# VectorE adds the exponentials of two key tiles before the matmuls with ones

**Profiler page.** The page is one execution under the profiler, slowest core; times in us unless marked ns, Lnnn a source line. Parts: engine busy times, 40 slices in busy tenths (PEclk is TensorE's granted clock), DMA queues, the critical chain, the costliest instruction groups (busy, mean ns, idle before and its releaser), DMA issues.

```text
span 1796.1 us, 25638 instructions; the slowest of 8 cores (1778.2 to 1796.1 us)
## 1 busy us (share of the span) xinstructions
PE 1712.9 (95%) x8456; PEld 752.1 (42%) x8456; DVE 743.3 (41%) x1028; ACT 639.4 (36%) x1043; POOL 219.8 (12%) x326
## 2 busy tenths in 40 slices
PE   5999999999999999999999999999599989999995
PEld 2333333444444444444444444444234434444443
DVE  0134334226355343434434344343254645453374
ACT  0167777655312333333333333333143123131122
POOL 4000100009541000000000000000000000001000
PEclk9999999999999999999999999999899999999998
DMA  9625550637466566555666556554544654826515
GB/s 143 96 44 95 97 97 1 192 41 126 96 143 113 108 112 116 93 100 107 115 119 133 99 111 115 109 100 85 110 123 74 129 115 85 187 55 120 116 35 193
DMA packets 84750, 190.70 MB, mean 106 GB/s; under 512 B 11024, under 2 KB 44432, under 8 KB 82864
## 3 DMA queue, kind: packets, MB, share of 16 engines
q0 software_dynamic: 39696, 128.22, 41.6%
q1 hardware_dynamic: 44640, 57.17, 11.0%
q10 hardware_dynamic: 288, 3.67, 1.0%
HBM read 280.94 MB, written 29.36 MB: 173 GB/s over the span
## 4 chain that ended last, share of the span: by engine, by line
PE 86%; DMA 7%; issue 2%; ACT 2%; DVE 1%; POOL 1%; SPq 0%; ACTq 0%; DVEq 0%; POOLq 0%
PE ps L624 51%; PE ps L450 11%; PE ps L807 6%; DMA wgroup<-wd 3%; PE ps L615 2%; PE ps L599 2%; PE ps L463 2%; PE ps L479 2%; DMA wkv<-wkv 2%; PE ps L692 2%; PE ps L482 2%; PE ps L584 2%; DMA zscratch<-zt 1%; PE ps L506 1%; PE ps L498 1%
## 5 line engine op out<-in xcount | busy, mean ns | idle before, releaser
L624 PE MATMUL ps<-tsum,wsum 128*128 128x512 bf16 x1392 | 305.2, 379 | 0.0
L624 PE MATMUL ps<-xm,wgroup 128*128 128x512 bf16 x928 | 209.8, 379 | 0.0
L624 PEld LDWEIGHTS ps<-tsum,wsum 128*128 128x128 bf16 x1392 | 136.2, 98 | 164.2
L861 ACT ACTIVATE e<-ps 128x1024 bf16<-128x1024 f32 x192 | 148.4, 808 | 62.4 <-PE ps L463 62.4
L624 PEld LDWEIGHTS ps<-xm,wgroup 128*128 128x128 bf16 x928 | 90.8, 98 | 109.3
L1135 DVE SCALAR_TENSOR_TENSOR hact<-ps,fmisc,silu 128x512 bf16<-128x512 f32 x70 | 52.5, 750 | 183.8 <-ACT silu L922 183.1
L450 PE MATMUL ps<-xbuf,wq 128*128 128x512 bf16 x512 | 126.5, 381 | 0.0
L1182 DVE TENSOR_TENSOR p<-ps,p 128x512 f32<-128x512 f32 x58 | 40.0, 692 | 195.6 <-PE ps L624 195.6
L450 PE MATMUL ps<-att,wo 128*128 128x512 bf16 x512 | 117.6, 379 | 0.0
L913 ACT CAST zt<-ps 128x512 bf16<-128x512 f32 x128 | 74.7, 583 | 112.5 <-PE ps L584 92.7
L1411 POOL DMA_DIRECT2D wgroup<-wu x64 | 34.3, 538 | 593.4 <-PE ps L624 576.3
(11 more groups left out here) (157 smaller groups left out, 2233.4 us busy)
## 6 DMA issues: line engine op xcount, KB each, us to landing
wgroup<-wu POOLq DMA_DIRECT2D x64, 512.0 KB, 8.4
wgroup<-wg POOLq DMA_DIRECT2D x64, 512.0 KB, 12.6
wgroup<-wd POOLq DMA_DIRECT2D x56, 512.0 KB, 10.3
zscratch<-zt SPq DMA_DIRECT2D x128, 128.0 KB, 6.8
zset<-zscratch SPq DMA_DIRECT2D x12, 1024.0 KB, 16.2
wq<-wq POOLq DMA_DIRECT2D x16, 512.0 KB, 7.0
wo<-wo POOLq DMA_DIRECT2D x16, 512.0 KB, 9.6
r<-x SPq DMA_DIRECT2D x8, 1024.0 KB, 11.1
```

The costliest lines, as they stand in the source:

```text
L624: mm = t.matmul(out, weights[:, k, :], moving[:, k, :], start=(first and k == 0), stop=(k == 7), skip_group_check=True)
L861: s.activation(out=e3[n % NE][:, :, c0:512], in_=pS[:, n % 2, :, c0:512], func=AF.Exp, scale=0.125).then_inc(sc_e, 1)
```

**Timings so far.**

| | before |
|---|---|
| time, median of 3 | 1799.16 us |
| the profiled execution's own time | 1797.67 us |
| its span (slowest core, 3) | 1796.1 us |
| spans of the 8 cores | 1778.2 to 1796.1 us |
| TensorE (PE) busy | 1712.9 us, 95% |
| VectorE (DVE) busy | 743.3 us, 41% |
| ScalarE (ACT) busy | 639.4 us, 36% |
| attention's matmuls with ones (L482), first to last start | 94.2 to 336.1 us |
| 140 to 180 us: PE, DVE, ACT busy of 40 | 39.80, 16.91, 28.86 us |
| 300 to 340 us: PE, DVE, ACT busy of 40 | 38.68, 14.79, 26.55 us |
| granted TensorE clock from 68 to 380 us | 1.00 |

**Computes.**

```python
scores = jnp.einsum('bqhd,bkhd->bhqk', q, k) / np.sqrt(HEAD_DIM)   # 32 heads of 64, 8 key/value heads
scores = jnp.where(mask, scores, neg)                               # causal, inside segments of 1024
probs = jax.nn.softmax(scores, axis=-1)
out = jnp.einsum('bhqk,bkhd->bqhd', probs, v).reshape(B, Q, -1)
return out @ Wo.T
...
x = layernorm(x + attention(x))
x = layernorm(x + ffn(x))     # Hadamard transforms, up/gate 2048 to 8192, silu, down 8192 to 2048
```

**Change tried.** A double step's two tiles `e` are added by VectorE into a new buffer `es` (two of them), over the columns that both tiles have (from `c1` on). The matmuls with ones then read `es` once for both tiles; the first 128 columns of a diagonal tile pair, which only the first tile has, still get a matmul of their own from `e`. All four matmuls with V of a double step now run first, and the matmuls with ones behind them, which wait for VectorE's sum. ScalarE's reuse of an `e` buffer waits for the end of the double step that read it. `FILLS` is as before.

```diff
+    es_t = [at(f"es{k}", (196 + 2 * k) * KB, 1024, BF16) for k in range(2)]
...
         def values(n):
...
             for a in range(2):
-                t.matmul(pX[0][64 * a:64 * a + 64, c0:512], v4[:, kt, 2 * (p // 4) + a, :], e3[n % NE][:, a, c0:512],
-                         start=(kt == 0), stop=(kt == 4 * h + 3))
-            for a in range(2):
-                i = t.matmul(pX[1][64 * a:64 * a + 64, c0:512], ones128[:, 0:64], e3[n % NE][:, a, c0:512],
+                i = t.matmul(pX[0][64 * a:64 * a + 64, c0:512], v4[:, kt, 2 * (p // 4) + a, :], e3[n % NE][:, a, c0:512],
                              start=(kt == 0), stop=(kt == 4 * h + 3))
+            if n % 2 == 1:
+                i.then_inc(pe_pv, 1)
+
+        def denominators(d):
+            gi, kt = STEPS[2 * d]
+            h = GROUPS[gi][1]
+            c0, c1 = first_col(h, kt), first_col(h, kt + 1)
+            if c0 < c1:
+                for a in range(2):
+                    t.matmul(pX[1][64 * a:64 * a + 64, c0:c1], ones128[:, 0:64], e3[(2 * d) % NE][:, a, c0:c1],
+                             start=(kt == 0), stop=False)
+            t.wait_ge(ve_es, d + 1)
+            for a in range(2):
+                i = t.matmul(pX[1][64 * a:64 * a + 64, c1:512], ones128[:, 0:64], es3[d % 2][:, a, c1:512],
+                             start=(kt == 0 and c0 == c1), stop=(kt == 4 * h + 2))
             i.then_inc(pe_pv, 1)
...
                 values(2 * d - 2)
                 values(2 * d - 1)
+                denominators(d - 1)
...
                 if n >= NE:
-                    s.wait_ge(pe_pv, n - NE + 1)
+                    s.wait_ge(pe_pv, 2 * ((n - NE) // 2) + 2)
...
+        def pair_sum(d):
+            gi, kt = STEPS[2 * d]
+            c1 = first_col(GROUPS[gi][1], kt + 1)
+            if on_diagonal(2 * d):
+                v.wait_ge(ve_mask, MASKS[2 * d + 1])
+            else:
+                v.wait_ge(sc_e, 2 * d + 2)
+            if d >= 2:
+                v.wait_ge(pe_pv, 2 * (d - 2) + 2)
+            v.tensor_tensor(out=es3[d % 2][:, :, c1:512], in0=e3[(2 * d) % NE][:, :, c1:512],
+                            in1=e3[(2 * d + 1) % NE][:, :, c1:512], op=ALU.add).then_inc(ve_es, 1)
...
                     if on_diagonal(n):
                         mask(n)
+                pair_sum(d - 1)
```

More of the change, by code:

```diff
@@ L355, in build_program @@
     sc_ln2, sc_rstd2, sc_row, sc_yk = sem("sc_ln2"), sem("sc_rstd2"), sem("sc_row"), sem("sc_yk")
-    ve_scl, ve_k, ve_f, ve_mask, ve_dr = sem("ve_scl"), sem("ve_k"), sem("ve_f"), sem("ve_mask"), sem("ve_dr")
+    ve_scl, ve_k, ve_f, ve_mask, ve_dr, ve_es = sem("ve_scl"), sem("ve_k"), sem("ve_f"), sem("ve_mask"), sem("ve_dr"), sem("ve_es")
     ve_att = sem("ve_att")
@@ L376, in build_program @@
     e3 = [e.rearrange("p (a n) -> p a n", a=2) for e in e_t]
+    es3 = [e.rearrange("p (a n) -> p a n", a=2) for e in es_t]
     wq3 = [w.rearrange("p (k j) -> p k j", k=16) for w in wq_t]
@@ L478, in values @@
             for a in range(2):
-                t.matmul(pX[0][64 * a:64 * a + 64, c0:512], v4[:, kt, 2 * (p // 4) + a, :], e3[n % NE][:, a, c0:512],
-                         start=(kt == 0), stop=(kt == 4 * h + 3))
+                i = t.matmul(pX[0][64 * a:64 * a + 64, c0:512], v4[:, kt, 2 * (p // 4) + a, :], e3[n % NE][:, a, c0:512],
+                             start=(kt == 0), stop=(kt == 4 * h + 3))
+            if n % 2 == 1:
[9 more added lines that the diff above has]
+            t.wait_ge(ve_es, d + 1)
             for a in range(2):
-                i = t.matmul(pX[1][64 * a:64 * a + 64, c0:512], ones128[:, 0:64], e3[n % NE][:, a, c0:512],
-                             start=(kt == 0), stop=(kt == 4 * h + 3))
+                i = t.matmul(pX[1][64 * a:64 * a + 64, c1:512], ones128[:, 0:64], es3[d % 2][:, a, c1:512],
+                             start=(kt == 0 and c0 == c1), stop=(kt == 4 * h + 2))
             i.then_inc(pe_pv, 1)
```

**Effect.** New time over old: 0.9974, so close to no change.

The changed kernel took 1796.12 us (median of 22 runs) against 1800.65 us for the kernel before in 22 runs beside it: 4.5 us less, a ratio of 0.9974 with a 95% interval from 0.9967 to 0.9981. That is a small gain, clear of the noise. (Ratios leave out runs in which one die ran at a lower clock, up to 16% longer, and no trace is read on such a die.)

The account below looks back on a forecast made before the run. TensorE and ScalarE were taken to bind attention by turns. Of at most 13.4 us of TensorE saved, about 7 us was to arrive, with no wait for VectorE's sums, giving 1792 us, from 1784 to 1802.

Parts of the forecast that it names:

- this mechanism: In attention TensorE and ScalarE bind by turns; where the exponential ends last, a shorter TensorE gains nothing.
- The most that TensorE could give: Matmuls with ones in attention: 32768 columns fewer, 64 x 0.21 = 13.4 us of TensorE, at most 0.75%.
- I take half as arriving: Attention: fills stay placed and scores wait for exponentials, so about 7 us of the 13.4 us arrives.
- I count no wait for them: Sums on VectorE: scores, fills and matmuls with V come before TensorE asks for them, so no wait.
- the prediction's strongest objection: Sums queue behind masks, drain and apply on VectorE; TensorE waits 0.15 us in 96 double steps, 14 us: 1806 us.
- The sums' own time: VectorE's adds of 65536 columns at the mask's rate: up to 1.15 us per full double step, 73 us in all.

**Why the prediction was right, and which of its steps were not.**

The forecast was 1792 us from 1799, 7 us less, in a range from 1784 to 1802; measured were 1796.12 against 1800.65, 4.5 us less (ratio 0.9974, 0.9967 to 0.9981). Direction and range held, but the range held no change at all too, so the test is the size: it was too large by a half, and the step that put TensorE's wait for the sums at nothing was wrong.

**The main cause of the outcome: ScalarE's chain ends last in most double steps, so most of the TensorE time taken out turned into idle time of TensorE.** The scores of a double step wait until both exponentials of the one before are done. Before the change the scores came within 0.17 us of the end of the exponentials in 60 of 95 double steps, where 0.11 us is the least that occurs. Of the 13.4 us taken out 8.9 didn't arrive, and by the traces 6.6 of these are missing in the four of six kinds of double step to which those 60 belong. With the exponentials halved for most steps, in both kernels, the change brought 8.8 us in attention instead of 4.5. And with 6.7 of the 13.4 us of matmuls put back, in the double steps with full columns alone, attention took 239.7 us against the change's 239.4: half of what the change takes out of TensorE had bought almost nothing. The prediction had this mechanism, from one double step that ended on ScalarE and one that ended on TensorE.

**The most that TensorE could give, 13.4 us.** It was counted from columns: 64 pairs of matmuls with 512 columns, at 0.21 us. With the exponentials halved 8.8 us arrived, and by the traces the longer wait for sums accounts for another 3.7; this fits.

**"I take half as arriving."** This was a guess from two double steps, and a third arrived, 4.5 of 13.4 us. With the sums left out 6.3 us arrived, nearly the half: for ScalarE's chain alone the guess came close, which is luck, since two double steps couldn't show it. Of the 2.5 us by which 7 us was too large, 1.8 are the wait in the next step. The trace of before had the better number. For each of the six kinds of double step (by the half of the queries and the place in the group), the time from the end of the exponentials to the next scores says how much TensorE time can be taken out before ScalarE sets the pace: 0.11 us is the floor, and four of the six kinds stood at 0.12 to 0.27. Only what was removed within the room of its own double step counts.

**"I count no wait for them", the sums.** This step failed. The prediction took the scores, the fills and the matmuls with V for long enough that VectorE's sum is ready when TensorE asks for it. Without the sums, with TensorE's work unchanged, attention took 237.6 us instead of 239.4: TensorE waited 1.8 us. The wait isn't spread over all double steps, as the prediction's strongest objection had it (0.15 us in each of 96, 14 us); it falls nearly all on one kind, the second double step of a group for the first half (2.459 us with the sums, 2.342 without, 16 times). There the sum stands on VectorE behind the copy of the group before (0.69 us) and two masks (0.48), and where the plan gives five or four fills (matmuls of the projections) instead of six, TensorE is there first in five of six double steps. The order of the queue on VectorE and the number of fills would have told. VectorE's work as such cost nothing: sums of the same shapes added to the kernel before, over other data and read by nothing, left attention at 243.9 us and the whole at 0.9998.

**The sums' own time, 73 us by the mask's 287 ns for 256 elements.** It was 49.3 us; 256 elements took 293 ns, but 1024 took 687. A fixed part of about 160 ns (an estimate from these two times) was scaled with the columns. "VectorE: DVE Perf Modes" in the Trainium skill, section "Side-by-side: where the cycles go for N=2048 bf16", has about 150 cycles of set-up, 8 to fill the pipe and two bf16 elements per cycle at 0.96 GHz for such an operation; by that the estimate for 1024 elements is 698 ns, and the trace's 687 ns agree within 2%.

**Reading TensorE as busy.** From 140 to 180 us TensorE was busy for 39.80 of 40 us before the change, and yet it ended last by more than 0.06 us in only about a third of the double steps. The Trainium skill's "Perfetto Trace Analysis", section "Identifying the Most-Contended Engine", warns that matmul busy time is not a good measure of how close a kernel is to the roofline, since matmuls are pipelined; this trace agrees: in attention TensorE still counts as busy for 39.05 of 40 us after the change (140 to 180 us, core 2), while it waits for ScalarE in most double steps. The list of waits hides it too. In the kernel after, 68 to 345 us (who waits for whom, total us, times, longest):

```profile
PEld ps L465 <- issue: 32.9, 83, 1.3
...
PE ps L465 <- ACT e L876: 6.5, 20, 0.9
...
PEld ps L496 <- issue: 2.1, 6, 0.6
...
PE ps L496 <- DVE es L1084: 0.7, 2, 0.4
```

The matmuls' own lines name ScalarE with 6.5 us and VectorE's sums with 0.7, where leaving the sums out gave back 1.8. The weight load ahead of a matmul stands idle first, and the list puts that under "issue": the load ahead of the matmuls with ones has 2.1 us there, in six double steps, which are the six that wait for a sum. The load ahead of the scores has 32.9, but not all of it is a wait for ScalarE, since a load stood idle for 0.20 us also where TensorE ended last. The idle time of the loads and the distance from the releaser's end are what to read.

**What to carry to other kernels.**

Where two engines hand work to and fro, take the gap between the releaser's end and the next start, for each kind of step, as the room for a saving: what is removed beyond that gap becomes idle time, and work put into idle time is nearly free (6.7 us cost 0.3 here). To find which engine paces a loop, shorten the other engine's part in both kernels, and see whether the change grows. A sum moved to another engine needs a place in that engine's queue where nothing long stands before it, in the shortest step as well as the mean one.

**What the runs showed of the hardware.**

A semaphore wait on ScalarE took time even when what it waits for had come over 3 us before. In the kernel before, with VectorE's sums added, read by nothing, and a third wait on ScalarE ahead of each exponential, the waits follow each other by 0.055 us, and 28 double steps in which ScalarE ends last grew by 0.05 to 0.06 us each. Attention took 246.1 instead of 243.9 us; these double steps are 1.6 us of that, and the rest, in which other double steps became longer and shorter, isn't explained.

Where TensorE waited for VectorE, the weight load came 0.12 us behind the end of the sum; where its scores waited for ScalarE, 0.11 us behind the end of the exponential.

In one double step of the changed kernel (244 to 247 us) VectorE's sum started 0.35 us later than its masks explain: the wait ahead of it, fulfilled long before, came 0.42 us behind the one before it instead of 0.07. On all 8 cores TensorE needed 1.26 us there from its matmuls with V to the next scores, and 0.91 in the three double steps of the kind that follow. With 32 of VectorE's sums left out and their matmuls put back it needed 0.91 there too. The cause stays open.
